# Attention's transfers in another order and shape: parts behind pack loads, loads of 16 rows, sums by 128 rows, the ratio in odd rounds

## The chip, the cores and the metric

The kernel runs on one core of one Trainium2 chip. The metric is the device time of one execution in microseconds. Three runs of the kernel before gave 1302.8, 1307.99 and 1309.16 us; their median is 1307.99.

## The reference, cut to what matters

A Flamingo block of two layers works on `x` and a context, both 64 batches of 64 positions by 256. The change touches only the first step, cross attention along the feature axis with 8 heads:

```python
# xn = layernorm(x); q = xn, k = v = ctx, each (batch, 64, 256); a head has 8 of the 64 rows
qk = einsum('bhdq,bhdl->bhql', qh, kh) / sqrt(8)     # 256 x 256 for each of 512 (batch, head) pairs
ret = einsum('bhql,bhdl->bhdq', softmax(qk, -1), vh)
x = x + tanh(g_xattn[0]) * gamma * ret
```

Behind it come a ternary feed-forward layer, a decayed scan over the context that is reduced to one row for each batch, and a routed feed-forward layer with 8 experts, each added to `x`.

## The kernel before, in words

The work is laid out by hand: every engine has its own program, and semaphores order them. `TILES` is 32; a tile holds two batches (128 rows of `x`), and so 16 pairs of batch and head. Attention runs through the 32 tiles, and then `tokens` runs the rest in 8 chunks of 4 tiles.

For one tile T, attention does this:

- POOL cuts the context and the normalized `x` into three bf16 parts each (`split`, six parts in all, `parts`), so that products in bf16 keep the precision of fp32. It also makes the rates of the normalization, which ACT applies (`normalize`), and DVE the statistics.
- SP stores the parts to a scratch in DRAM (`store_parts`, lines 151 and 152, two buffers) and loads them back in the layout that the score products want (`load_pack`, line 165): a pack has 48 rows for each of two batches (row 24 to 47 and 0 to 23 come by a load each), a key side and a query side, and there are five pack slots. Query-side and key-side rows pair each part of one with each part of the other that counts.
- PE makes the scores twice. The first time (line 468) only their maxima are wanted, which DVE reduces out of PSUM (line 426). POOL cuts the maxima into two parts, PE turns them (line 481), ACT copies them out (`copy_maxima`, line 352), and SP moves them into two further rows of the pack (`load_maxima`, line 171), so that the second product (line 463, 50 rows) gives the scores less their maxima. ACT takes the exponential (line 377).
- PE multiplies the exponentials with the values (line 497); ACT copies the sums and denominators out (`copy_pv`). For each pair of tiles SP stores the sums to DRAM (`store_pv`, line 180, two stores), gathers the denominators (line 184), and DVE inverts them. The inverses go out (`store_inverse`), POOL having multiplied the gain in, and sums and inverses come back in the layout of `x` (`load_ratio`, lines 199 and 202). POOL multiplies the two and adds them to `x` (`add`).

PE runs 43 heads (`LEAD`) ahead with the first product. Three PSUM banks take the second product and the turned maxima in one ring; a place in it is free when ACT has read what stood there three places earlier (`wait_for_place`).

The order on SP is one list for all transfers (`sync`), a round m for each tile. It issues from one queue in this order: the maxima of tile m+1; in even rounds the inverses; the pack of tile m+4; in even rounds the ratio and the store of sums; the parts of tile m+5; in even rounds the values of the next pair; in odd rounds up to m = 21 the rows of `x` and of the context. An instruction that waits holds everything behind it. A pack load waits for the store of its parts to land, and a store of parts for POOL's parts and for the pack load that read the same scratch buffer. ACT issues eight loads of weights of its own, one a tile from tile 4 on, two of them of 1 MB.

At the start DVE writes ones into the query side of the five packs (`ones`, 128x2048), between them the statistics of the first tiles and the gain, which waits for ACT's tanh, and then the constants of the decay, before its first maximum.

Of the kernel before, what the change touches and what calls it, by code (L numbers as in the profile page):

```python
# [64 lines left out]
def attention(nc, t, ctx):  # L65

    with ExitStack():
# [67 lines left out]
        def sync(sp):  # L135
# [9 lines left out]
            def store_parts(T):  # L145
                u = T % 2
                sp.wait_ge(sem("parts"), 2 * T + 2)
                if T >= 2:
                    sp.wait_ge(sem(f"pack_in{(T - 2) % SLOTS}"), 64 * ((T - 2) // SLOTS + 1))
                done = sem(f"parts_out{u}")  # L150
                sp.dma_start(parts_dram[u, 1:7].rearrange("t r l -> r t l"), parts[:, u, :, :]).then_inc(done, 16)
                sp.dma_start(parts_dram[u, 0:8:7].rearrange("t r l -> r t l"), parts[:, u, 0:6:5, :]).then_inc(done, 16)

            def load_pack(T):
                u, s = T % 2, T % SLOTS
                sp.wait_ge(sem(f"parts_out{u}"), 32 * (T // 2 + 1))
                at_least(sp, sem("s2_head"), PER_TILE * (T - SLOTS + 1))
                if T < SLOTS:
                    sp.wait_ge(sem("pack_ones"), T + 1)
                terms = parts_dram[u].rearrange("t (d b r) l -> b t d (r l)", d=DH, b=2)  # L160
                for b in range(2):
                    for at, first, apart in ((0, 1, 3), (24, 0, 5)):
                        src = bass.AP(terms.tensor, terms[b, first].offset,
                                      [[P * D, 3], [2 * HEADS * D, DH], [apart * P * D, 2], [1, HEADS * D]])
                        sp.dma_start(pack[64 * b + at:64 * b + at + 24, s, :, :, :].rearrange("p k h l -> p k (h l)"), src  # L165
                                     ).then_inc(sem(f"pack_in{s}"), 16)
# [7 lines left out]
            def store_pv(j):  # L174
                u = j % 2
                sp.wait_ge(sem("pv_sb"), 4 * j + 4)
                if j >= 2:
                    sp.wait_ge(sem("num_in"), 16 * (j - 1))
                for w in range(2):
                    sp.dma_start(pv_dram[u, :, w], pv_sb[:, u, w, :, :].rearrange("p t l -> p (t l)")  # L180
                                 ).then_inc(sem(f"pv_out{u}"), 16)
                at_least(sp, sem("inverse"), j - 1)
                row = 14 * D
                sp.dma_start(den[:, u, :], bass.AP(t["second"], 8 * row + 6 * D + 4 * u * D, [[16 * row, 8], [1, 4 * D]])
                             ).then_inc(sem(f"den_in{u}"), 16)
# [9 lines left out]
            def load_ratio(j):  # L195
                u = j % 2
                sp.wait_ge(sem(f"pv_out{u}"), 32 * (j // 2 + 1))
                at_least(sp, sem("x_done"), j)
                sp.dma_start(num, t["num_dram"][u]).then_inc(sem("num_in"), 16)
                sp.wait_ge(sem(f"inverse_out{u}"), 16 * (j // 2 + 1))  # L200
                src = inverse_dram[u].rearrange("(r l) -> r l", l=2 * D).unsqueeze(0).to_broadcast([DH, 2 * HEADS, 2 * D])
                sp.dma_start(factor, src).then_inc(sem("factor_in"), 16)
# [9 lines left out]
            for m in range(-5, TILES):  # L212
                j = m // 2
                if 0 <= m + 1 < TILES:
                    load_maxima(m + 1)
                if m % 2 == 0 and 0 <= j - 2:
                    store_inverse(j - 2)
                if 0 <= m + 4 < TILES:
                    load_pack(m + 4)
                if m % 2 == 0 and 0 <= j - 2:  # L220
                    load_ratio(j - 2)
# [6 lines left out]
                if 0 <= m + 5 < TILES:  # L228
                    store_parts(m + 5)
# [9 lines left out]
        def gpsimd(pool):  # L239
# [3 lines left out]
            def split(T, k, src):  # L243
                u, done, order = T % 2, sem("split"), 2 * T + 1 - k
                hi, mid, lo = (parts[:, u, 5 - i if k else i, :] for i in range(3))
# [60 lines left out]
            def add(j):  # L306
                rows = x[:, 2 * j:2 * j + 2, :].rearrange("p t l -> p (t l)")
                pool.wait_ge(sem("num_in"), 16 * (j + 1))
# [6 lines left out]
            for m in range(-5, TILES - 2):  # L315
# [15 lines left out]
                if m % 2 == 1 and 0 <= back:  # L331
                    add(back)
# [4 lines left out]
        def scalar(act):  # L337
# [16 lines left out]
            def copy_pv(U):  # L354
# [3 lines left out]
                if j >= 2:  # L358
                    act.wait_ge(sem(f"pv_out{j % 2}"), 32 * (j // 2))
                    act.wait_ge(sem(f"den_in{j % 2}"), 16 * (j // 2))  # L360
# [11 lines left out]
            for i in range(HEADS_ALL):  # L372
# [11 lines left out]
                if at == 15 and m + 2 < TILES:  # L384
                    copy_maxima(m + 2)
# [4 lines left out]
        def vector(dve):  # L390
# [19 lines left out]
            for T in range(2):  # L410
                statistics(T)
            dve.wait_ge(sem("tanh"), 1)
            nc.vector.tensor_tensor(t["gain0"][:, :], t["tanh"][:, 0:1], t["g"][:, 4:5], ALU.mult).then_inc(sem("gain0"), 1)
            ones(2)
            for T in range(2, 5):
                statistics(T)
            ones(3)
            ones(4)
# [21 lines left out]
        def tensor(pe):  # L440
            pe.wait_ge(sem("identb"), 1)

            def step(i):

                j, r = i + LEAD, None
                if j < HEADS_ALL:
# [3 lines left out]
                    if at == 0:  # L450
                        pe.wait_ge(sem(f"pack_in{T % SLOTS}"), 64 * (T // SLOTS + 1))
# [88 lines left out]
def tokens(nc, t, ctx):  # L540

    with ExitStack():
# [326 lines left out]
        def _(act):  # L869
# [137 lines left out]
            for q in range(4):  # L1007
                a_high(0, q)
            spread(0)
# [676 lines left out]
def program(nc, a, out):  # L1686
    with ExitStack() as ctx:
# [68 lines left out]
        t["parts_dram"] = nc.dram_tensor("parts_scratch", (2, 8, P, D), BF16, kind="Internal").ap()  # L1756
        pv_dram = nc.dram_tensor("pv_scratch", (2, 8, 2, 2 * DH, 2 * D), F32, kind="Internal").ap()
        t["pv_dram"] = pv_dram
        t["num_dram"] = [pv_dram[u].rearrange("r u k l -> k (r u) l")[0:DH] for u in range(2)]
# [76 lines left out]
```

## Time and profile before

| | us |
|---|---|
| median of three runs | 1307.99 |
| the profiled execution, device time | 1310.58 |
| its span, first to last instruction | 1308.9 |
| last copy of maxima in attention, from the span's start | 403.28 |

The profile's page gives for the whole span PE 91% busy, DVE 75%, ACT 54%, POOL 47%, and the lines of attention among the costliest groups: line 426 on DVE with 256 instructions, 299.5 us; line 377 on ACT with 512, 280.7 us; lines 463 and 468 on PE with 1024 each, 178.2 and 177.6 us; line 497 on PE with 2048, 171.2 us. The DMA engines moved 172 to 207 GB/s in the first ten of 40 slices of the span (32.7 us each), and mostly less than 45 after the fifteenth. Of the chain of work that ended last, 10% of the span is DMA, nearly all of it the store of parts.

Such shares mix stages with different limits, so the rows below are taken stage by stage: where an engine starts late, what it waited for, and when the transfer was issued that it waited for. A transfer has a row on SP's queue when it is issued; the row's duration is the time that the issue took, not the transfer's.

### The profile page before, as it was taken

How to read it: one execution, taken by the hardware profiler on the slowest of the kernel's cores; microseconds unless marked ns; L12 is line 12 of the kernel's file. 1: busy time of each engine (PE TensorE's matmuls, PEld its weight loads, DVE VectorE, ACT ScalarE, POOL GpSimd, SP SyncE). 2: the span in 40 equal slices, each digit the busy share in tenths (PEclk: the TensorE clock that was granted, in tenths of full speed). 3: DMA queues.
4: the chain of work that ended last, by engine and by line, in shares of the span. 5: the costliest groups of instructions: out<-in, count | busy, mean ns of one | idle time of the engine just before them, and what ended most of it. 6: DMA issues, size and time to landing. Idle time of an engine off the chain costs nothing.

```text
span 1308.9 us, 23821 instructions
## 1 busy us (share of the span) xinstructions
PE 1189.1 (91%) x8650; PEld 564.4 (43%) x8724; DVE 982.0 (75%) x1816; ACT 710.8 (54%) x1226; POOL 616.0 (47%) x872
## 2 busy tenths in 40 slices
PE   0787888888889879999999999999999999999999
PEld 0232332333333434464454445446446446446445
DVE  6997797998989677875885785696687687677444
ACT  1387787888888737436425534624633643643220
POOL 6454666666643324623642651651561472353241
PEclk9998897999999969999999999999999999999999
DMA  6667777677663421001100100100100100010000
GB/s 172 179 181 206 192 207 195 206 195 196 177 164 126 141 64 25 25 1 33 33 1 25 41 1 25 42 1 17 30 20 17 25 25 17 17 33 1 18 1 17
DMA packets 103788, 101.05 MB, mean 77 GB/s; under 512 B 41719, under 2 KB 80632, under 8 KB 103416
## 3 DMA queue, kind: packets, MB, share of 16 engines
q1 hardware_dynamic: 102662, 96.89, 26.6%
q10 hardware_dynamic: 1010, 2.63, 0.8%
q8 instruction: 70, 1.15, 0.4%
q14 instruction: 46, 0.38, 0.1%
HBM read 60.70 MB, written 30.41 MB: 70 GB/s over the span
## 4 chain that ended last, share of the span: by engine, by line
PE 48%; DVE 24%; DMA 10%; issue 5%; SPq 5%; ACT 4%; POOL 4%; ACTq 0%; DVEq 0%; POOLq 0%
PE bank L1403 37%; DMA parts_scratch<-second 9%; DVE neg_max L426 6%; DVE sm L1024 4%; DVE st L1029 2%; PE bank L463 2%; PE bank L1494 2%; SPq L165 2%; ACT d L941 2%; POOL sm L768 1%; PE bank L497 1%; PE bank L1539 1%; PE bank L1514 1%; DVE main L1040 1%; DVE main L1047 1%
## 5 line engine op out<-in xcount | busy, mean ns | idle before, releaser
L1403 PE MATMUL bank<-main,area 128*128 128x512 bf16 x1983 | 445.7, 379 | 7.6 <-DVE main L1040 4.0
L426 DVE TENSOR_REDUCE neg_max<-bank 128x4 f32<-128x1024 f32 x256 | 299.5, 1212 | 48.2 <-PE bank L468 47.5
L377 ACT ACTIVATE main<-bank 128x512 f32<-128x512 f32 x512 | 280.7, 604 | 66.0 <-PE bank L463 62.0
L1403 PEld LDWEIGHTS bank<-main,area 128*128 128x128 bf16 x2016 | 196.1, 98 | 248.5 <-DVE main L1040 9.9
L463 PE MATMUL bank<-area 50*128 50x256 bf16 x1024 | 178.2, 282 | 48.6 <-DVE neg_max L426 16.4
L468 PE MATMUL bank<-area 48*128 48x256 bf16 x1024 | 177.6, 293 | 37.7 <-DMA area<-parts_scratch 22.1
L1403 PE MATMUL bank<-second,area 128*128 128x512 bf16 x826 | 198.2, 386 | 7.7 <-ACT main L878 3.4
L878 ACT ACTIVATE main<-bank 128x512 f32<-128x512 f32 x112 | 66.7, 596 | 222.9 <-PE bank L1403 222.9
L779 POOL TENSOR_TENSOR main<-main,second 128x512 f32<-128x512 f32 x56 | 72.7, 1298 | 215.0 <-issue 135.5
L497 PE MATMUL bank<-main,area 128*32 128x256 f32 x2048 | 171.2, 408 | 0.3 <-ACT main L377 0.3
L1040 DVE TENSOR_TENSOR main<-main,bank 128x512 f32<-128x512 f32 x112 | 76.9, 687 | 112.4 <-ACT main L878 111.3
L463 PEld LDWEIGHTS bank<-area 50*128 50x128 bf16 x1024 | 68.2, 96 | 187.9 <-DVE neg_max L426 75.0
L1403 PEld LDWEIGHTS bank<-second,area 128*128 128x128 bf16 x864 | 83.2, 99 | 105.5 <-ACT main L878 8.1
L784 POOL TENSOR_TENSOR main<-main,second 128x512 f32<-128x512 f32 x56 | 89.0, 1589 | 59.6 <-DVE main L1040 59.6
L1403 PE MATMUL bank<-area,main 128*128 128x256 bf16 x864 | 102.8, 273 | 0.0
L1403 PEld LDWEIGHTS bank<-area,main 128*128 128x128 bf16 x864 | 82.3, 98 | 18.1 <-issue 6.7
L468 PEld LDWEIGHTS bank<-area 48*128 48x128 bf16 x1024 | 66.6, 97 | 50.2 <-issue 24.2
L941 ACT ACTIVATE d<-x,sm 128x256 f32<-128x256 f32 x64 | 33.2, 590 | 98.6 <-POOL sm L772 98.6
L790 POOL TENSOR_TENSOR main<-main 128x512 f32<-128x512 f32 x56 | 81.6, 1457 | 4.4
L1047 DVE TENSOR_TENSOR main<-main 128x512 bf16<-128x512 f32 x56 | 68.9, 1230 | 0.4
L497 PEld LDWEIGHTS bank<-main,area 128*32 128x32 f32 x2048 | 41.5, 110 | 58.1 <-issue 50.9
L811 POOL TENSOR_SCALAR hq<-h 128x1024 bf16<-128x1024 f32 x32 | 33.5, 1046 | 66.3 <-DVE h L1137 66.3
(174 smaller groups left out, 1514.0 us busy)
## 6 DMA issues: line engine op xcount, KB each, us to landing
area<-parts_scratch SPq DMA_DIRECT2D x128, 192.0 KB
parts_scratch<-second SPq DMA_DIRECT2D x32, 384.0 KB, 5.1
pv_scratch<-second SPq DMA_DIRECT2D x32, 256.0 KB
parts_scratch<-second SPq DMA_DIRECT2D x32, 128.0 KB, 7.2
area<-in_values_dram SPq DMA_DIRECT2D x16, 256.0 KB, 5.7
area<-pv_scratch SPq DMA_DIRECT2D x16, 256.0 KB
area<-inverse_scratch SPq DMA_DIRECT2D x16, 256.0 KB
h<-summaries SPq DMA_DIRECT2D x32, 128.0 KB
```

The source lines that it names most:

```text
L377: nc.scalar.activation(probs[:, i % PROBS, :, :].rearrange("p a q -> p (a q)"), s2[:, place_of_head[i] % 3, :], ACT.Exp, scale=SCALE).then ...
L426: nc.vector.tensor_reduce(neg_max[:, T % 2, :, h, :], s1[:, 2 * (n % 2):2 * (n % 2) + 2, :].rearrange("p b (m l) -> p b m l", m=2), AX.X, ...
L463: last = nc.tensor.matmul(s2[:, r % 3, k * D:(k + 1) * D], second[rows2, 1, k * P:(k + 1) * P], second[rows2, 0, :], start=True, stop=True)
L468: last = nc.tensor.matmul(s1[:, 2 * (n % 2) + b1, k * D:(k + 1) * D], first[rows1, 0, k * P:(k + 1) * P], first[rows1, 1, :], start=True, ...
L497: last = nc.tensor.matmul(pv[32 * j:32 * j + 32, u, :], vT[:, T % 2, a, b, h, :], probs[:, (4 * k + 2 * e + b) % PROBS, a, :], start=(g == ...
L779: nc.gpsimd.tensor_tensor(w0[:, f % 2, :], gated[:, o % 2, :], rw_rows[:, 0, :], ALU.mult).then_inc(sem("weighted"), 1)
L784: nc.gpsimd.tensor_tensor(w1[:, f % 2, :], gated[:, o % 2, :], rw_rows[:, 1, :], ALU.mult).then_inc(sem("weighted"), 1)
L790: nc.gpsimd.tensor_tensor(wc[:, f % 2, :], w0[:, f % 2, :], w1[:, f % 2, :], ALU.add).then_inc(sem("mixed"), 1)
L878: nc.scalar.activation(sil[:, o % 2, :], X[:, 2 * (f % 2), :], ACT.Silu).then_inc(sem("silu"), 1)
L1040: nc.vector.tensor_tensor(gated[:, o % 2, :], sil[:, o % 2, :], X[:, 2 * (f % 2) + 1, :], ALU.mult).then_inc(sem("gated"), 1)
L1047: nc.vector.tensor_tensor(gc_lo[:, f, :], wc[:, f % 2, :], gc_hi[:, f, :], ALU.subtract).then_inc(sem("gc_lo"), 1)
L1403: last = mm(out, lhs[a], rhs[b], start=start and i == k == 0, stop=stop and 3 * i + k == n - 1, skip_group_check=True)
```

## The change

The parts of a tile are stored in six blocks and a seventh that repeats the last, instead of six and a repeat at either end, and POOL writes them in another order. A pack comes in six loads of 16 rows instead of four of 24. The store of sums is one transfer of 128 rows of 4 KB instead of two whose DRAM side is 8 blocks of 16 rows of 2 KB; the ratio's sums come back in two loads, one for each half of the rows. In SP's rounds the pack load now follows the maxima at once, and the store of parts follows the pack load; the inverses, ratio and sums come behind. The ratio moves to odd rounds (from round 28 on it stays in even ones), and POOL's addition a round later. ACT copies the maxima after head 14 of a tile instead of 15. DVE writes the ones of packs 2 to 4 before it waits for the tanh. Before the first `spread` ACT waits until the sums are stored. Counts of semaphores that follow from this are left out here.

```diff
@@ -146,10 +146,10 @@
                 if T >= 2:
-                    sp.wait_ge(sem(f"pack_in{(T - 2) % SLOTS}"), 64 * ((T - 2) // SLOTS + 1))
+                    sp.wait_ge(sem(f"pack_in{(T - 2) % SLOTS}"), 96 * ((T - 2) // SLOTS + 1))
                 done = sem(f"parts_out{u}")
-                sp.dma_start(parts_dram[u, 1:7].rearrange("t r l -> r t l"), parts[:, u, :, :]).then_inc(done, 16)
-                sp.dma_start(parts_dram[u, 0:8:7].rearrange("t r l -> r t l"), parts[:, u, 0:6:5, :]).then_inc(done, 16)
+                sp.dma_start(parts_dram[u, 0:6].rearrange("t r l -> r t l"), parts[:, u, :, :]).then_inc(done, 16)
+                sp.dma_start(parts_dram[u, 6], parts[:, u, 5, :]).then_inc(done, 16)
@@ -159,10 +159,10 @@
                 for b in range(2):
-                    for at, first, apart in ((0, 1, 3), (24, 0, 5)):
+                    for at, first, apart in ((0, 1, 2), (16, 1, 3), (32, 0, 5)):
                         src = bass.AP(terms.tensor, terms[b, first].offset,
-                                      [[P * D, 3], [2 * HEADS * D, DH], [apart * P * D, 2], [1, HEADS * D]])
-                        sp.dma_start(pack[64 * b + at:64 * b + at + 24, s, :, :, :].rearrange("p k h l -> p k (h l)"), src
+                                      [[2 * HEADS * D, 2 * DH], [apart * P * D, 2], [1, HEADS * D]])
+                        sp.dma_start(pack[64 * b + at:64 * b + at + 16, s, :, :, :].rearrange("p k h l -> p k (h l)"), src
                                      ).then_inc(sem(f"pack_in{s}"), 16)
@@ -175,10 +175,9 @@
                 if j >= 2:
-                    sp.wait_ge(sem("num_in"), 16 * (j - 1))
-                for w in range(2):
-                    sp.dma_start(pv_dram[u, :, w], pv_sb[:, u, w, :, :].rearrange("p t l -> p (t l)")
-                                 ).then_inc(sem(f"pv_out{u}"), 16)
+                    sp.wait_ge(sem("num_in"), 32 * (j - 1))
+                sp.dma_start(pv_dram[u].rearrange("r k w l -> (r k) (w l)"), pv_sb[:, u, :, :, :].rearrange("p w t l -> p (w t l)")
+                             ).then_inc(sem(f"pv_out{u}"), 16)
                 at_least(sp, sem("inverse"), j - 1)
@@ -194,9 +193,10 @@
                 u = j % 2
-                sp.wait_ge(sem(f"pv_out{u}"), 32 * (j // 2 + 1))
+                sp.wait_ge(sem(f"pv_out{u}"), 16 * (j // 2 + 1))
                 at_least(sp, sem("x_done"), j)
-                sp.dma_start(num, t["num_dram"][u]).then_inc(sem("num_in"), 16)
+                for w in range(2):
+                    sp.dma_start(num[w:P:2, :], t["num_dram"][u][:, w]).then_inc(sem("num_in"), 16)
                 sp.wait_ge(sem(f"inverse_out{u}"), 16 * (j // 2 + 1))
@@ -213,11 +213,13 @@
                     load_maxima(m + 1)
+                if 0 <= m + 4 < TILES:
+                    load_pack(m + 4)
+                if 0 <= m + 5 < TILES:
+                    store_parts(m + 5)
                 if m % 2 == 0 and 0 <= j - 2:
                     store_inverse(j - 2)
-                if 0 <= m + 4 < TILES:
-                    load_pack(m + 4)
-                if m % 2 == 0 and 0 <= j - 2:
+                if 0 <= j - 2 and (m % 2 == 1 and m < TILES - 4 or m % 2 == 0 and m >= TILES - 4):
                     load_ratio(j - 2)
@@ -225,8 +227,6 @@
                     store_pv(j - 1)
-                if 0 <= m + 5 < TILES:
-                    store_parts(m + 5)
                 if m % 2 == 0 and 0 <= j + 1 < TILES // 2:
@@ -242,7 +242,7 @@
                 u, done, order = T % 2, sem("split"), 2 * T + 1 - k
-                hi, mid, lo = (parts[:, u, 5 - i if k else i, :] for i in range(3))
+                hi, mid, lo = (parts[:, u, i, :] for i in ((5, 4, 3) if k else (1, 2, 0)))
                 nc.gpsimd.tensor_copy(hi, src).then_inc(done, 1)
@@ -328,8 +328,8 @@
                     rate(m + 6)
-                if m % 2 == 1 and 0 <= back:
-                    add(back)
+                if m % 2 == 0 and 0 <= back - 1 or m == TILES - 3:
+                    add(back - (m % 2 == 0))
                 if m == 28:
@@ -381,7 +381,7 @@
                     act.dma_start(dst, src).then_inc(prep("early"), 16)
-                if at == 15 and m + 2 < TILES:
+                if at == 14 and m + 2 < TILES:
                     copy_maxima(m + 2)
@@ -409,13 +409,13 @@
                 statistics(T)
+            ones(2)
+            ones(3)
+            ones(4)
             dve.wait_ge(sem("tanh"), 1)
             nc.vector.tensor_tensor(t["gain0"][:, :], t["tanh"][:, 0:1], t["g"][:, 4:5], ALU.mult).then_inc(sem("gain0"), 1)
-            ones(2)
             for T in range(2, 5):
                 statistics(T)
-            ones(3)
-            ones(4)
             t["decayed"](dve)
@@ -1006,6 +1006,8 @@
                 a_high(0, q)
+            for u in range(2):
+                act.wait_ge(att(f"pv_out{u}"), 16 * TILES // 4)
             spread(0)
@@ -1753,10 +1755,10 @@
         t["summ_dram"] = nc.dram_tensor("summaries", (NB, HEADS, D), F32, kind="Internal").ap()
-        t["parts_dram"] = nc.dram_tensor("parts_scratch", (2, 8, P, D), BF16, kind="Internal").ap()
-        pv_dram = nc.dram_tensor("pv_scratch", (2, 8, 2, 2 * DH, 2 * D), F32, kind="Internal").ap()
+        t["parts_dram"] = nc.dram_tensor("parts_scratch", (2, 7, P, D), BF16, kind="Internal").ap()
+        pv_dram = nc.dram_tensor("pv_scratch", (2, 8, 2 * DH, 2, 2 * D), F32, kind="Internal").ap()
         t["pv_dram"] = pv_dram
-        t["num_dram"] = [pv_dram[u].rearrange("r u k l -> k (r u) l")[0:DH] for u in range(2)]
+        t["num_dram"] = [pv_dram[u].rearrange("r k w l -> k w r l")[0:DH] for u in range(2)]
         t["inverse_dram"] = nc.dram_tensor("inverse_scratch", (2, 2 * HEADS * 2 * D), F32, kind="Internal").ap()
```

## Rows read from the trace of the kernel before

**Rows 1.** Windows: stretch, us, busy of five engines, PEclk, DMA share, GB/s
```profile
66.00:88.00 22.00, 19.88 (x272) 7.33 (x267) 19.83 (x21) 19.86 (x41) 12.27 (x30) 1.00 0.66 181
```
**Rows 2.** Timeline of ACT, two lines: start us, us, engine, line, out<-in, count
```profile
74.39 1.75 ACT L377 ACTIVATE main<-bank 128x512 f32<-128x512 f32 x3
76.03 0.25 ACT L352 COPY neg_rows<-bank 64x128 bf16<-64x128 bf16 x1
86.78 0.25 ACT L352 COPY neg_rows<-bank 64x128 bf16<-64x128 bf16 x1
119.80 0.25 ACT L352 COPY neg_rows<-bank 64x128 bf16<-64x128 bf16 x1
136.13 0.25 ACT L352 COPY neg_rows<-bank 64x128 bf16<-64x128 bf16 x1
147.27 0.25 ACT L352 COPY neg_rows<-bank 64x128 bf16<-64x128 bf16 x1
162.42 0.25 ACT L352 COPY neg_rows<-bank 64x128 bf16<-64x128 bf16 x1
195.88 0.25 ACT L352 COPY neg_rows<-bank 64x128 bf16<-64x128 bf16 x1
210.80 0.25 ACT L352 COPY neg_rows<-bank 64x128 bf16<-64x128 bf16 x1
403.28 0.25 ACT L352 COPY neg_rows<-bank 64x128 bf16<-64x128 bf16 x1
```
**Rows 3.** Timeline of SP's queue before the first long step
```profile
105.58 7.68 SPq L152 DMA_DIRECT2D parts_scratch<-second  x1
118.12 3.32 SPq L165 DMA_DIRECT2D area<-parts_scratch  x4
```
**Rows 4.** Timeline of SP's queue, two rounds late in attention
```profile
356.14 1.55 SPq L165 DMA_DIRECT2D area<-parts_scratch  x4
370.48 0.41 SPq L151 DMA_DIRECT2D parts_scratch<-second  x1
379.22 1.56 SPq L165 DMA_DIRECT2D area<-parts_scratch  x4
```
**Rows 5.** Timeline of PE around one copy of the maxima (idle, releaser)
```profile
75.13 0.27 PE L463 MATMUL bank<-area 50*128 50x256 bf16 x1 [0.28 <-DVE neg_max L426]
75.45 0.64 PE L497 MATMUL bank<-main,area 128*32 128x256 f32 x8
76.43 0.27 PE L463 MATMUL bank<-area 50*128 50x256 bf16 x1 [0.33 <-ACT neg_rows L352]
```
**Rows 6.** Waits, 66 to 403 us: engine, line, releaser: us, times, longest
```profile
PE bank L463 <- ACT neg_rows L352: 9.2, 26, 0.7
POOL area L296 <- DMA area<-in_values_dram: 33.1, 9, 9.4
```
**Rows 7.** Timeline of DVE at the start
```profile
14.21 0.34 DVE L413 TENSOR_TENSOR gain<-tanh,g 128x1 f32<-128x1 f32 x1 [7.76 <-ACT tanh L366]
19.55 0.18 DVE L397 BATCH_NORM_AGGREGATE mean_var<-stat 128x2 f32<-128x6 f32 x1 [1.07 <-POOL rstd L270]
22.24 1.76 DVE L406 MEMSET area<- 128x2048 bf16 x1 [0.38 <-issue]
27.72 3.47 DVE L426 TENSOR_REDUCE neg_max<-bank 128x4 f32<-128x1024 f32 x3
```
**Rows 8.** Timeline of PE at the start
```profile
22.09 1.04 PE L468 MATMUL bank<-area 48*128 48x256 bf16 x8 [22.09 <-DMA area<-parts_scratch]
```
**Rows 9.** Timeline of POOL, end of one tile's parts
```profile
80.21 0.67 POOL L252 TENSOR_TENSOR second<-rest,second 128x256 bf16<-128x256 f32 x1
```
**Rows 10.** Windows in which one kind of transfer moves alone: packs, then sums
```profile
381.00:384.00 3.00, 2.67 (x40) 0.94 (x34) 2.29 (x3) 2.31 (x5) 2.24 (x3) 1.00 0.76 172
389.20:392.20 3.00, 2.58 (x35) 0.99 (x37) 2.79 (x3) 2.68 (x6) 0.23 (x4) 1.00 0.52 197
```
**Rows 11.** DMA issues: out<-in, queue, count, KB each
```profile
main<-in_L_ffn_w_dram ACTq DMA_DIRECT2D x2, 1024.0 KB
```

More of the change, by code:

```diff
@@ L307, in add @@
                 rows = x[:, 2 * j:2 * j + 2, :].rearrange("p t l -> p (t l)")
-                pool.wait_ge(sem("num_in"), 16 * (j + 1))
+                pool.wait_ge(sem("num_in"), 32 * (j + 1))
                 pool.wait_ge(sem("factor_in"), 16 * (j + 1))
@@ L358, in copy_pv @@
                 if j >= 2:
-                    act.wait_ge(sem(f"pv_out{j % 2}"), 32 * (j // 2))
+                    act.wait_ge(sem(f"pv_out{j % 2}"), 16 * (j // 2))
                     act.wait_ge(sem(f"den_in{j % 2}"), 16 * (j // 2))
@@ L450, in step @@
                     if at == 0:
-                        pe.wait_ge(sem(f"pack_in{T % SLOTS}"), 64 * (T // SLOTS + 1))
+                        pe.wait_ge(sem(f"pack_in{T % SLOTS}"), 96 * (T // SLOTS + 1))
                     if b1 == 0:
```

## The prediction, made before the change was built or run

> **What bounds the kernel now.** I read the windows first, then the order of one recurring instruction, then the waits, and last the chain of waits inside single tiles. Attention takes the first 403 us of a 1308.9 us span; the diff touches nothing behind it but one wait. In an undisturbed stretch all four engines are nearly full: PE 19.88, DVE 19.83 and ACT 19.86 of 22 us, with the DMA engines at 0.66 [rows 1]. There no engine is the limit alone; the limit is the loop in which they hand work on.
>
> ACT's copy of the turned maxima (line 352) happens once a tile, so its starts are the clock of the stage [rows 2]. 76.03 to 86.78 is a tile of 10.75 us, 136.13 to 147.27 one of 11.14; good tiles alternate between the two, 10.945 on average. From 76.03 to 403.28 there are 28 steps, 327.25 us; at 10.945 they would be 306.5. So 20.8 us are lost, and three steps hold most of it: 119.80 to 136.13 (16.33), 147.27 to 162.42 (15.15) and 195.88 to 210.80 (14.92), which over 10.75 are 5.58 + 4.40 + 4.17 = 14.15 us.
>
> Those are late transfers. At 105.58 SP needs 7.68 us to issue the second parts store, because the queue before it is full, and the pack load that waits for it starts at 118.12 [rows 3]. Late in the stage SP's own loop takes 379.22 - 356.14 = 23.08 us for two rounds [rows 4], where compute needs 21.89: the transfers are the slower loop, and the lead of five pack slots is being eaten. The store issued at 370.48 lies behind 512 KB of ratio and 512 KB of sums; the next load waits for it until 379.22, 8.7 us.
>
> Inside a good tile one wait recurs: PE stands 0.33 us for ACT's copy of the maxima [rows 5], 26 times, 9.2 us in all [rows 6]. ACT does that copy behind three exponentials that start at 74.39 [rows 2]. PE had ended its value products by 76.09 and starts at 76.43.
>
> **The change, part by part.** The sum is against the profiled run's own 1310.58 us (span 1308.9 and 1.7 around it), which lies 2.6 above the median of the three runs shown, 1307.99.
>
> *The copy of the maxima one exponential earlier.* Today three exponentials of about 0.55 us stand before it; then two. It is done by about 75.75 instead of 76.28, so PE starts when its products end, 76.43 - 0.33 = 76.10. The next maximum on DVE and everything behind it in the loop moves by the same 0.33. 28 tiles give 28 x 0.33 = 9.2 us. If DVE or ACT closes the loop instead it is 0; below nothing, the last exponential is pushed 0.25 us a tile, 7 us, if ACT decides. I take 9, because the wait is a row and what ACT delays is needed only three places later in the ring of banks.
>
> *The memsets of packs 2 to 4 earlier.* DVE stands 7.76 us for the tanh at 14.21, and later does the memsets of packs 3 and 4 at 20.1 and 22.24 in front of the decay constants and the first maximum, 27.72 [rows 7]. Three memsets at 1.76 and 0.38 between them are 6.4 us and fit into the 7.76. The constants then start when the last statistics end, 19.73 instead of 24.0, and the first maximum comes at 27.72 - 4.27 = about 23.5. PE's first matmul is at 22.09 [rows 8], so 5.0 is the most. Gain 4.2; 0 if pack 1 or 2 lands late. Pack 2's store now precedes the 1 MB of blanks, which helps.
>
> *Transfers.* Per tile SP issues six pack loads instead of four: 1.55 / 4 = 0.39 each [rows 4], 0.8 us more; per pair of tiles one more load for the ratio and one store fewer for the sums. That lies inside time in which SP waits. The parts shrink from 512 to 448 KB.
>
> The store of parts moves up, past inverse, ratio and sums. Pool has the parts ready at 80.21 + 0.67 = 80.88, 4.85 us after ACT's copy [rows 9]; SP will then have spent about 1.3 on the maxima and 2.3 on the pack, so it waits on Pool some 1.2 us a round. Behind that wait stand inverse, sums and values in even rounds, ratio and rows in odd ones. Values are the ones that matter: Pool already stands 33.1 us for them [rows 6]. In even rounds they now follow 512 KB of sums but no ratio, are issued some 8 us into the round and are wanted 16 us into it: no new wait. The ratio is a round later, and so is Pool's addition.
>
> Only the pack and the store itself then lie before a store: 768 KB at 172 GB/s [rows 10] are 4.6 us, 448 KB at 197 are 2.3, so a store issued at 4.9 lands about 10.5 us into its round, just when the next pack wants it (10.4 + 1.3). The transfer loop falls under the compute loop, and the stalls go. Bounds: 0 (they only move) to 20.8. I take 15, nearest to the three stalls of 14.15, less about 2 us that I leave in: the 2 MB of weights on ACT's queue [rows 11] still fall into tiles 4 and 5.
>
> Does the new shape speed up the transfer itself? While packs alone move, the DMA share is 0.76, 172 GB/s; while the sums alone move, it is 0.52 at 197 [rows 10]. Twelve and eight of sixteen engines, that is; 14.3 GB/s an engine for packs, 24.6 for sums. The Trainium skill (DMA: Bandwidth & Descriptors, "Why a DMA increments its semaphore by 16 and not by 1") says a copy runs on the largest number up to 16 that divides the slowest dimension of both sides. By that rule, which the two shares bear out, loads of 16 rows and the store of 128 rows use all sixteen, while the ratio's halves stay on eight.
>
> But pack engines run at 58% of the others' rate, so something other than the count of engines holds them. The Trainium skill (SBUF — State Buffer, "Door 1: The DMA port swizzle") says bandwidth follows the ports that the partitions reach, four partitions to a port. By that rule 16 partitions reach four ports where 24 reach six, and this edit is a loss; no row here settles it. By the first rule alone the sum below stays as it is, since compute then sets the pace; by the second it is the rival of 1327.
>
> I take the pack's time as unchanged, 4.6 us, between 2.0 (sixteen engines at 24.6 GB/s) and 6.9 (two thirds of 172 GB/s).
>
> The wait before `spread` is for sums stored some 50 us before: nothing.
>
> Sum: 9 + 4.2 + 15 - 2 = 26.2 us. 1310.6 - 26.2 = **1284**.
>
> **Rivals.**
> *Half of it.* The copy and the start give 13, but the stalls in 105 to 215 us stay at half, since weights, rows and ratio still meet there (odd rounds now hold ratio and rows, 1 MB beside pack and store): 1310.6 - 13 = 1297. For it: DVE and PE were late in those tiles for bytes, not only for order. Against it: the late stores stood behind a full queue that the new order empties.
> *The loads of 16 rows are slower (the other side).* If a pack's rate goes with the rows that one load reaches, it falls to 115 GB/s and a pack takes 6.9 us, 2.3 more a tile. The old loop was 23.08 / 2 = 11.54 a tile; less 0.7 for sums on sixteen engines (half of 512 KB at 197 GB/s, per pair 1.3 us) and 0.7 for order and smaller parts it becomes 12.4, against 11.69 on average now: 28 x 0.75 = 21, less 4.2 at the start and nothing for the copy, since compute waits: 1327. It decides from where pack plus the rest passes 11.7 us a tile, a pack above about 6.2 us. For it: 14.3 against 24.6 GB/s an engine. Against it: several short loads may overlap better than a few long ones. The Trainium skill's page SBUF — State Buffer, "Door 1: The DMA port swizzle", speaks for this rival.
> *The stalls move.* SP, held at the store by Pool, sends values and ratio later; Pool and ACT then stall where PE did, and DVE closes the loop as before. The start alone remains, 1306.
>
> **Numbers.** Forecast 0.60 (by itself 1276 to 1293), half 0.16, slower loads 0.14, stalls moved 0.10. The range 1274 to 1308 leaves out the slower loads and little of the rest. A measurement can tell about 0.5%, 6.5 us, from no change: faster 0.77, same 0.09, slower 0.14.
>
> **What would show it.** Copies of line 352's kind at 10.4 and 10.8 us steps, none over 13; PE's wait for ACT's copy gone or under 2 us; the first maximum at about 23.5; pack-only stretches at a share near 1.0 with more than 172 GB/s. Wrong if steps of 12 us run through the stage and PE waits for pack loads (slower loads), if Pool's wait for values grows beyond 33 us (stalls moved), or if the copy's wait goes and the step stays 10.75.

## The result, and the profile after it

| | before | after | after, rows of a load three apart |
|---|---|---|---|
| median, us (lowest to highest, runs) | 1307.99 (1302.8 to 1311.14, 9) | 1297.05 (1293.54 to 1301.48, 9) | 1279.94 (1276.12 to 1281.28, 5) |
| ratio to before, 95% interval | | 0.9919 [0.9899, 0.9939] | 0.978 [0.9763, 0.9798] |
| profiled execution, us (span) | 1310.58 (1308.9) | 1295.4 (1293.7) | 1276.58 (1274.8) |
| last copy of the maxima, us | 403.28 | 385.82 | 368.54 |

The change made the kernel 10.9 us faster by the medians, where I forecast 24 (1284); 1297 lies inside the range, at the time that I gave for my rival "half of it". The third column is the first experiment, one line away from the change. The two profiled executions of before and after lie on opposite sides of their medians, so what follows accounts for 15.2 us of span, not 10.9. A good step below is a tile without a stall; what the stalls lose is the time of the last 28 steps over 28 good ones.

The clock of the stage first, as in [rows 2]: the timeline of ACT after the change, its copies of the maxima.

```profile
71.16 0.25 ACT L352 COPY neg_rows<-bank 64x128 bf16<-64x128 bf16 x1
81.52 0.25 ACT L352 COPY neg_rows<-bank 64x128 bf16<-64x128 bf16 x1
...
123.70 0.25 ACT L352 COPY neg_rows<-bank 64x128 bf16<-64x128 bf16 x1
138.85 0.27 ACT L352 COPY neg_rows<-bank 64x128 bf16<-64x128 bf16 x1
...
171.73 0.25 ACT L352 COPY neg_rows<-bank 64x128 bf16<-64x128 bf16 x1
187.74 0.25 ACT L352 COPY neg_rows<-bank 64x128 bf16<-64x128 bf16 x1
...
385.82 0.27 ACT L352 COPY neg_rows<-bank 64x128 bf16<-64x128 bf16 x1
```

A good tile is 10.36 us (71.16 to 81.52) and the next 10.73, on average 10.545 where it was 10.945: over 28 steps 11.2 us won. The first of these copies comes at 71.16 instead of 76.03: 4.9 won. But 71.16 to 385.82 is 314.66 us, and 28 good steps would be 295.3: 19.4 are still lost, in steps such as 123.70 to 138.85 (15.15) and 171.73 to 187.74 (16.01). Before it was 20.8. So the stalls gave 1.4 of the 15 that I took. The sum is 17.5, of which 2.3 are lost again behind the last copy (907.9 us to the end against 905.6); I did not follow those.

The waits from 66 to 400 us, two of before and then those of after, against [rows 6]: engine, line, releaser, total us, times, longest.

```profile
PE bank L463 <- DMA area<-parts_scratch: 7.0, 6, 2.0
PE bank L463 <- DMA area<-neg_rows: 3.9, 1, 3.9
```
```profile
POOL area L296 <- DMA area<-in_values_dram: 17.9, 10, 2.6
PEld bank L463 <- DMA area<-neg_rows: 11.6, 6, 4.2
PE bank L463 <- DMA area<-neg_rows: 8.6, 5, 3.7
POOL area L310 <- DMA area<-inverse_scratch: 5.0, 3, 2.4
PE bank L463 <- ACT neg_rows L352: 0.2, 1, 0.2
```

PE's wait for ACT's copy is gone (0.2 for 9.2), and GpSimd's (POOL's) wait for the values is about halved (17.9 for 33.1). PE no longer waits for packs (7.0 before). It waits more for the maxima to come back from their own small DMA, 8 KB each: five times, 8.6 us, where before it was once, 3.9. One chain of waits of after, from 144 us on, shows how this comes about: start, us, what.

```profile
144.28 0.38 SPq L151
144.70 10.15 DMA parts_scratch<-second
...
162.84 0.71 SPq L171
163.59 12.47 DMA area<-neg_rows
176.12 0.60 PE bank L463 x2
```

This store of parts needs 10.15 us to land, where I worked with 5.6 (issued at 4.9, landed at 10.5 of its round). It is a slow one: the median for its larger piece is 5.4, and was 5.1 before. The 8 KB of maxima issued at 162.84 need 12.47. Ahead of them on the same queue stand the pack, the parts, the ratio and the rows, all issued from 154.86 on, 2240 KB; that these hold the maxima up is read from that order, and no run moves the maxima to another queue. And the stretch windows of the stage, as in [rows 1], for before and for after:

```profile
60.00:360.00 300.00, 258.88 (x3298) 93.92 (x3294) 258.48 (x270) 248.10 (x510) 184.48 (x411) 0.95 0.71 192
```
```profile
60.00:360.00 300.00, 265.11 (x3426) 94.88 (x3422) 267.40 (x278) 256.98 (x532) 189.15 (x419) 0.96 0.91 197
```

The DMA engines are busy for 0.91 of the time instead of 0.71 and move 197 GB/s instead of 192. They are busy longer for nearly the same bytes.

A stall costs more than its wait. Windows of after around the one at 172 us (PE's busy time is the second number, the granted clock the third from the end):

```profile
168.00:172.40 4.40, 3.93 (x53) 1.37 (x49) 4.37 (x6) 4.03 (x9) 1.79 (x4) 1.00 1.02 123
172.40:176.10 3.70, 0.04 (x4) 0.00 (x0) 0.12 (x1) 0.09 (x1) 3.40 (x6) 0.69 0.95 237
176.10:178.00 1.90, 1.88 (x16) 0.63 (x16) 1.21 (x1) 1.24 (x3) 0.42 (x1) 0.50 0.70 242
178.00:180.00 2.00, 2.00 (x20) 0.62 (x18) 1.24 (x2) 0.93 (x2) 1.41 (x3) 0.50 0.34 114
180.00:182.00 2.00, 1.79 (x24) 0.62 (x18) 1.25 (x2) 1.72 (x4) 0.72 (x2) 0.83 0.52 136
```

PE does nothing for 3.7 us and then works some 4 us at a granted clock of 0.50, the lower of its two levels (1.2 GHz). The step is 16.01, 5.3 over a good one, for a wait of 3.7; I take the rest for the cost of the lower clock, which no run here separates.

### The profile page after: what moved, and what is told of

It reads as the page before. It is cut to its first block, busy times and chain, and to the rows that moved or that the text cites. A ratio compares the mean times of both kernels' runs of the same rounds, so it can differ in the third digit from the quotient of the medians.

```text
span 1293.7 us, 23886 instructions
## 1 busy us (share of the span) xinstructions
PE 1185.3 (92%) x8650; PEld 561.8 (43%) x8724; DVE 980.2 (76%) x1816; ACT 709.2 (55%) x1226; POOL 618.8 (48%) x872
## 4 chain that ended last, share of the span: by engine, by line
PE 51%; DVE 24%; DMA 8%; issue 6%; ACT 5%; POOL 5%; SPq 2%; ACTq 0%; DVEq 0%; POOLq 0%
PE bank L1405 37%; DVE neg_max L426 7%; DMA parts_scratch<-second 4%; DVE sm L1026 4%; DMA area<-neg_rows 3%; PE bank L463 3%; PE bank L497 2%; DVE st L1031 2%; PE bank L1496 2%; POOL sm L768 2%; ACT d L941 2%; SPq L165 1%; PE bank L1541 1%; PE bank L1516 1%; DVE main L1042 1%
```

## Experiments

The theory: the order of the transfers is good, but loads that write 16 neighbouring rows of SBUF are slow, whatever number of engines carries them. The rivals: the bytes or the order are the trouble; or the gain of the compute edits was never there.

**Rows of a load three apart** (label spread3). The same 16-row loads, the same bytes, each load now filling every third row of its block of 48; the terms in a pack are only permuted, alike for queries and keys.

```diff
-  pack[64 * b + at:64 * b + at + 16, s, ...]
+  pack[64 * b + at // 16:64 * b + 48:3, s, ...]
```

> The kernel after, with one line changed: each load of 16 rows goes to every third row of the pack's 48 instead of to 16 neighbours. Same engines, bytes, order and count of loads. Theory 'neighbours': 16 neighbouring rows share too few ways into the memory, so sixteen engines move a pack no faster than twelve did; spread rows lower the DMA share from about 0.93 to under 0.85 in 120 to 360 us, the lost time in attention falls from 19 us to under 8, and the run takes 1283 to 1289 us. Theory 'order': the stalls come from what is queued before the maxima and the values (ratio and rows of x in one round); nothing changes, 1294 to 1301 us.

Measured 1279.94 us, ratio 0.978 [0.9763, 0.9798]: 28 us faster than before and 17 faster than the change. Its one wait of a compute engine for a load, its window and two of its copies:

```profile
POOL area L296 <- DMA area<-in_values_dram: 3.5, 3, 1.7
```
```profile
60.00:360.00 300.00, 271.74 (x3626) 98.23 (x3624) 281.20 (x290) 270.15 (x560) 195.26 (x438) 0.99 0.77 201
```
```profile
69.35 0.25 ACT L352 COPY neg_rows<-bank 64x128 bf16<-64x128 bf16 x1
...
368.54 0.27 ACT L352 COPY neg_rows<-bank 64x128 bf16<-64x128 bf16 x1
```

The DMA share falls from 0.91 to 0.77 at 201 GB/s, PE waits for no transfer, and 69.35 to 368.54 is 299.2 us, 3.9 over 28 good steps. The stalls lose 3.9 where before it was 20.8: 16.9 won, where I had forecast 15. On SP's queue the pack load hardly waits any more for the parts to land, here for after and then for spread3:

```profile
SPq L165 <- DMA parts_scratch<-second: 24.9, 16, 3.1
SPq L165 <- DMA parts_scratch<-second: 4.3, 4, 1.8
```

The median landing of the larger store of parts falls from 5.4 to 3.7 us, though nothing in that store changed.

**Loads of 24 neighbouring rows in the new order** (label rows24, timed again as rows24_again). The pack in four loads and the eight-block layout of the parts, both as before the change; the rest as changed.

```diff
-  for at, first, apart in ((0, 1, 2), (16, 1, 3), (32, 0, 5)):
+  for at, first, apart in ((0, 1, 3), (24, 0, 5)):
...
-      pack[64 * b + at:64 * b + at + 16, s, ...]
+      pack[64 * b + at:64 * b + at + 24, s, ...]
```

> The kernel after, but packs in four loads of 24 rows with the layout of parts of before (eight blocks stored instead of seven); order, store of sums, ratio, copy of the maxima and memsets as after. Theory 'neighbours': 24 rows have half as many ways again, so the pack's share returns to 0.76 while it moves alone, and what the order gives shows: 1283 to 1291 us. Theory 'order': the shape of the loads is not what stalls, 1295 to 1302 us, a little slower for the eighth block.

Measured 1292.48 us, ratio 0.9881 [0.9862, 0.9899], with runs from 1281.55 to 1294.95, too wide to read by itself; its profile is of the fastest of the five.

**The compute edits alone** (label compute_only). The kernel before with the copy at 14 and the memsets moved; all transfers as before.

```diff
-  if at == 15 and m + 2 < TILES:
+  if at == 14 and m + 2 < TILES:
```

> The kernel before with only the copy of the maxima one exponential earlier and the memsets of packs 2 to 4 ahead of the gain; all transfers as before. If these two are the whole gain of the change: tiles of 10.36 and 10.73 us between stalls, first maximum at about 23.6 us, stalls still about 20 us or a little more since the transfers' loop of 23 us a pair is now further from compute's 21.1; 1294 to 1300 us. If the transfers' new order carries a part of the gain, this one stays at 1300 to 1306 us.

Measured 1300.98 us, ratio 0.9944 [0.9922, 0.9966]. Its waits from 66 to 400 us and two of its copies:

```profile
POOL area L296 <- DMA area<-in_values_dram: 38.3, 11, 4.9
PE bank L463 <- DMA area<-parts_scratch: 16.4, 8, 4.3
PE bank L463 <- ACT neg_rows L352: 0.2, 1, 0.2
```
```profile
71.50 0.25 ACT L352 COPY neg_rows<-bank 64x128 bf16<-64x128 bf16 x1
...
396.98 0.27 ACT L352 COPY neg_rows<-bank 64x128 bf16<-64x128 bf16 x1
```

The good steps are 10.36 and 10.73 here too, but the copies that begin the stalls come sooner and the stalls are longer: one step is 17.03 us. From 71.50 to 396.98 are 325.48 us, 30.2 over 28 good steps, where before the stalls lost 20.8. Only 7 us of the 16 that step and start are worth reach the end: the transfers, which are as before, don't keep up, and PE's wait for packs grows from 7.0 to 16.4.

**The transfers alone, as changed** (label transfers_only). The change without the two edits just named (the diff the other way round).

> The kernel after without the earlier copy of the maxima and without the earlier memsets; all changes to the transfers stay. If order and shape cancel each other: 1305 to 1311 us, tiles of 10.75 and 11.14 us, stalls near 20 us, DMA share 0.85 to 0.95. If the transfers are better by themselves: 1294 to 1302 us with stalls under 10 us.

Measured 1306.04 us, ratio 0.9976 [0.9962, 0.9991]: 1.9 us. Order and shape together, which I thought worth 15 us, are worth nearly nothing without the compute edits (and 3.9 by medians with them, 1300.98 against 1297.05); PE's wait for the copy is back, 9.0 us in 25 pieces.

**The shapes by themselves** (label bench). Behind the last store of the changed kernel ten groups of seven loads, each group waited for before the next, all from the same rows of the scratch, 8 KB a row.

```diff
+  for i, (first, apart, rows) in enumerate(shapes):
+      for k in range(7):
...
+          dst = t["area"][first:first + apart * (rows - 1) + 1:apart, 4096 * k:4096 * k + 4096]
+          sp.dma_start(dst.rearrange("p (k l) -> p k l", k=2), src).then_inc(sem("bench"), 16)
+      sp.wait_ge(sem("bench"), 112 * (i + 1))
```

> The kernel after, and behind its last store ten groups of seven loads, each group alone, from the parts' scratch with rows of 2 x 4 KB as a pack has them: 24 and 16 neighbouring rows, 16 rows three apart, 24 two apart, 16 eight apart, 8 sixteen apart, 8 twelve apart, 4 neighbours, 4 rows 32 apart, 4 rows four apart. If only the number of engines counts (24.6 GB/s each, 12, 16, 16, 12, 16, 8, 8, 4, 4, 4 of them): 295, 390, 390, 295, 390, 197, 197, 98, 98, 98 GB/s. If rows that are close to each other disturb each other: the two groups of 8 are equal, and 4 rows 32 apart are as fast as 4 rows four apart. The Trainium skill (SBUF - State Buffer, Door 1: The DMA port swizzle) gives another pattern: four neighbours share a port, rows 32 apart share one too, so the groups reach 6, 4, 8, 8, 8, 4, 8, 1, 2 and 4 ports, which at about 26 GB/s each are 157, 105, 208, 208, 208, 105, 208, 26, 52 and 105 GB/s at most; by it the two groups of 8 differ twofold and the three groups of 4 go as 1 : 2 : 4.

The run took 1380.19 us, the added loads included. It is a single run. Windows around the ten groups, in this order: 24 neighbouring rows, 16 neighbouring, 16 three apart, 24 two apart, 16 eight apart, 8 sixteen apart, 8 twelve apart, 4 neighbouring, 4 apart by 32, 4 apart by 4; the last two numbers are the DMA share and GB/s.

```profile
1295.60:1304.40 8.80, 0.00 (x0) 0.00 (x0) 0.00 (x0) 0.00 (x0) 0.00 (x0) 0.50 0.72 156
1306.20:1314.00 7.80, 0.00 (x0) 0.00 (x0) 0.00 (x0) 0.00 (x0) 0.00 (x0) 0.50 0.95 118
1316.70:1323.30 6.60, 0.00 (x0) 0.00 (x0) 0.00 (x0) 0.00 (x0) 0.00 (x0) 0.50 0.88 139
1326.10:1335.50 9.40, 0.00 (x0) 0.00 (x0) 0.00 (x0) 0.00 (x0) 0.00 (x0) 0.50 0.66 147
1337.40:1342.10 4.70, 0.00 (x0) 0.00 (x0) 0.00 (x0) 0.00 (x0) 0.00 (x0) 0.50 0.64 195
1344.10:1348.50 4.40, 0.00 (x0) 0.00 (x0) 0.00 (x0) 0.00 (x0) 0.00 (x0) 0.50 0.38 103
1350.60:1355.60 5.00, 0.00 (x0) 0.00 (x0) 0.00 (x0) 0.00 (x0) 0.00 (x0) 0.50 0.30 92
1356.70:1364.00 7.30, 0.00 (x0) 0.00 (x0) 0.00 (x0) 0.00 (x0) 0.00 (x0) 0.50 0.24 31
1366.90:1370.90 4.00, 0.00 (x0) 0.00 (x0) 0.00 (x0) 0.00 (x0) 0.00 (x0) 0.50 0.17 56
1373.00:1377.80 4.80, 0.00 (x0) 0.00 (x0) 0.00 (x0) 0.00 (x0) 0.00 (x0) 0.50 0.16 48
```

A pack is 96 rows of 8 KB, 786 KB. By these rates, as an estimate, it takes 6.7 us at 118 GB/s, 5.0 at 156 (the old shape), 5.7 three apart and 4.0 eight apart. GB/s divided by 16 times the share is the rate of a busy engine: 16 neighbours 7.8 GB/s, three apart 9.9, eight apart 19.0; 4 neighbours 8.1, the spread fours 20.6 and 18.8. So sixteen engines that write neighbouring rows do less together than twelve (24 rows, 13.5 each), and four neighbouring rows show the same with hardly any traffic. That shows the shape of 16 neighbours as slow in isolation. But the bench does not rank the kernels: alone, 24 neighbours (156) move more than 16 rows three apart (139), and in the kernel they are the slower ones, as the next pair shows.

The Trainium skill (SBUF — State Buffer, "Door 1: The DMA port swizzle") says that DMA bandwidth goes with the number of ports that the partitions reach. The trace agrees for 16 neighbours against spread rows (118 against 139 and 195 GB/s) but not in all: by the table in that section 16 rows three apart and 16 eight apart reach eight ports each, and they moved 139 and 195; 24 neighbours reach six and 24 two apart reach eight, and they moved 156 and 147. Nor do the two groups of 8 differ twofold, as the expectation worked out by the Trainium skill's rule: they moved 103 and 92.

**24 rows two apart** (label rows24s2, timed again as rows24s2_again). As rows24, its loads interleaved.

```diff
-  for at, first, apart in ((0, 1, 3), (24, 0, 5)):
+  for at, first, apart in ((0, 1, 3), (1, 0, 5)):
...
-      pack[64 * b + at:64 * b + at + 24, s, ...]
+      pack[64 * b + at:64 * b + 48:2, s, ...]
```

> The kernel after with packs in four loads of 24 rows, each to every second row of 48 (before: 24 neighbours, which gave 1292.5 us). If it is the memory's ways and not the number of engines that holds the packs: the DMA share in 120 to 360 us falls from 0.77 to below 0.72 and the run takes 1278 to 1285 us on twelve engines, as 16 rows three apart did on sixteen (1279.9). If twelve engines are the limit: 1290 to 1295 us.

Measured 1280.79 us, ratio 0.9788 [0.9764, 0.9811]. The bench, which ran beside it, gave no advantage to 24 rows two apart; so both 24-row kernels were timed once more, side by side:

> The changed kernel with each pack in four loads of 24 neighbouring rows and the eight-block layout of the parts, as before the change: a second timing, beside the next kernel. Its first timing was 1292.5 us with runs from 1281.6 to 1295, and 24 rows two apart took 1280.8. But loads of 24 rows measured alone behind the last store moved 158 GB/s when the rows were neighbours and 148 when they were two apart. If the distance of the rows counts for 24 rows as well: 1290 to 1295 here against 1279 to 1283 for the next. If only the load of 16 neighbouring rows is slow: both within 4 us of each other, 1280 to 1287, and the first timing fell on the slow side of a wide scatter.

> The same with the 24 rows of a load two apart: 1279 to 1283 if its first timing repeats (1280.8); the difference from the kernel before it in this list is the question, as told there: 8 to 14 us if the distance counts for loads of 24 rows, under 4 if it doesn't.

Measured 1290.84 (1288.01 to 1292.17, ratio 0.9844 [0.9808, 0.9881]) against 1280.81 (1276.93 to 1281.92, 0.9772 [0.9737, 0.9808]). The 10 us repeat. Of the neighbours, the stage's window, SP's wait for the parts and two copies of the maxima; then, of the rows two apart, the window and the wait:

```profile
60.00:360.00 300.00, 266.53 (x3443) 95.25 (x3438) 268.36 (x278) 257.45 (x532) 189.16 (x421) 0.96 0.79 203
```
```profile
SPq L165 <- DMA parts_scratch<-second: 28.0, 20, 3.3
```
```profile
70.11 0.25 ACT L352 COPY neg_rows<-bank 64x128 bf16<-64x128 bf16 x1
...
384.01 0.28 ACT L352 COPY neg_rows<-bank 64x128 bf16<-64x128 bf16 x1
```
```profile
60.00:360.00 300.00, 271.96 (x3612) 98.05 (x3609) 280.55 (x289) 269.50 (x558) 195.25 (x434) 0.99 0.71 206
```
```profile
SPq L165 <- DMA parts_scratch<-second: 6.5, 5, 1.8
```

In the stage the neighbours keep the DMA engines at a share of 0.79 for 203 GB/s and those two apart at 0.71 for 206. With the neighbours, the loads of the kernel before in the new order, the stalls still lose 18.6 us (313.9 from 70.11 to 384.01), as in the change (19.4); with rows two apart it is 4.9. Not every execution shows it: the profile of the first timing, at 1281.55, loses 5.6, but the other ten of eleven executions with 24 neighbours took 1288 us or more. Why the advantage of rows two apart doesn't show when the loads run alone stays open; one guess, not tried, is that it takes other transfers beside them.

**Spread loads without the compute edits** (label spread_nocompute). As spread3 with the copy back at 15 and the memsets back.

> All of the transfers' change with 16 rows three apart, but the copy of the maxima and the memsets as in the kernel before. This is what the transfers bring when the shape is right: tiles of 10.75 and 11.14 us, lost time under 5 us (before: 20.8), so about 15 us less than before: 1291 to 1295 us. If the gain of 28 us came from compute alone once transfers keep up, it is nearer to before, 1298 to 1304 us.

Measured 1295.86 us, ratio 0.9892 [0.987, 0.9915]. Against spread3 the compute edits are worth 16 us by medians here, 15 by the ratios to before (28 steps of 10.94 instead of 10.545 are 11.1, the start 4.7, by the first copies at 41.20 and 36.49), about all of what the trace shows, and not the 7 of compute_only.

**Spread loads in the old order** (label spread_oldorder). As spread3 with SP's round, the round of the ratio and GpSimd's addition as before.

> 16 rows three apart, sums by 128 rows, copy and memsets as after, but the order of SP's rounds and POOL's addition as before (inverses, pack, ratio in even rounds, sums, parts last). Theory: shape alone is not enough, since a store behind ratio and sums still lands late: 1285 to 1295 us, lost time 5 to 12 us. Rival: with packs fast the order counts for nothing: 1278 to 1283 us.

Measured 1295.4 us, ratio 0.9894 [0.9875, 0.9913]: the order is worth 15 us once the loads are fast. Two runs split it. One puts only the ratio back into the even rounds (spread_even), one only the store of the parts back to the end of the round (spread_partslate).

```diff
-  if 0 <= j - 2 and (m % 2 == 1 and m < TILES - 4 or m % 2 == 0 and m >= TILES - 4):
+  if m % 2 == 0 and 0 <= j - 2:
       load_ratio(j - 2)
...
-  if m % 2 == 0 and 0 <= back - 1 or m == TILES - 3:
-      add(back - (m % 2 == 0))
+  if m % 2 == 1 and 0 <= back:
+      add(back)
```

> The changed kernel with each load of 16 rows going to every third row, and with the ratio's loads back in the even rounds and GpSimd's addition back in the odd ones; the parts stay stored behind the pack's loads. The kernel with the spread loads and the whole new order took 1280 us, that with the whole old order 1295, so the order is worth 15 us; this run and the next split it. Theory A (the place of the parts' store is what counts: with the old order SP waited 28.6 us in 15 pieces for the parts to land before it could load a pack, with the new one 4.3 in 4): 1280 to 1284 here, SP's waits for the parts under 10 us, ACT's copies of the maxima 10.4 or 10.7 us apart but for one or two. Theory B (the even rounds are overfull, as I predicted): 1289 to 1296, with steps over 12 us in the even rounds and GpSimd waiting more than 20 us for the values, as in the run of the whole old order (29.6).

```diff
-  if 0 <= m + 5 < TILES:
-      store_parts(m + 5)
   if m % 2 == 0 and 0 <= j - 2:
       store_inverse(j - 2)
...
       store_pv(j - 1)
+  if 0 <= m + 5 < TILES:
+      store_parts(m + 5)
```

> The changed kernel with each load of 16 rows going to every third row, and with the parts stored late in SP's round, behind the pv's store, as before; the ratio stays in the odd rounds. Theory A (the place of the parts' store counts): 1291 to 1296, SP waiting more than 20 us for the parts to land. Theory B (the even rounds count): 1280 to 1284, SP's waits for the parts under 10 us. If both of these two runs come out at 1285 to 1290 the order's 15 us are shared between its two parts.

Measured 1297.47 (ratio 0.9909 [0.9875, 0.9943]) and 1292.89 (0.9865 [0.9828, 0.9902]). Neither theory had this: each half undone alone loses most of the order's gain or all of it (17 and 13 us of 15, by medians). The waits from 66 to 400 us, of spread_even and then of spread_partslate, GpSimd's or PE's and SP's:

```profile
POOL area L296 <- DMA area<-in_values_dram: 59.3, 12, 8.6
...
SPq L165 <- DMA parts_scratch<-second: 15.3, 10, 4.9
SPq L202 <- DMA inverse_scratch<-inverse: 9.8, 10, 3.9
```
```profile
PE bank L463 <- DMA area<-parts_scratch: 13.8, 13, 2.5
...
SPq L165 <- DMA parts_scratch<-second: 32.8, 18, 5.1
```

The main wait differs, though GpSimd waits for values in the second kernel too (27.3 us, not shown). With the ratio in the round in which its inverse is stored, SP stands for that store (9.8 us, ten times), and sums and values are issued behind it: GpSimd waits 59.3 us for values. With the parts stored last, SP stands 32.8 us for them to land before it may load a pack, and PE waits for the packs.

## Why the prediction was wrong, point by point

**The step that failed** is "The transfer loop falls under the compute loop, and the stalls go", priced at 15 us. The stalls fell by 1.4; with the rows spread, by 16.9. The runs show three faults in it and in the sum.

- "I take the pack's time as unchanged, 4.6 us": it rose. Alone, by the rates of bench, the new shape takes 6.7 us where the old takes 5.0. I had two rules that pulled opposite ways and took a value between them, though the low rate of a pack engine, 14.3 GB/s against 24.6 for the sums [rows 10], spoke against more engines. In the kernel this is worth some 5 to 10 us: the old loads in the new order took 1292.48 and 1290.84 (ratios 0.9881 and 0.9844) against 1297.05 (0.9919).
- An unchanged pack would not have been enough. In those two timings the medians stay above 1284, though the interval of the second reaches 0.9808 and 1284 is 0.9817. In the profile of the second the stalls lose 18.6 us, and SP stands 28.0 us for parts to land. The landing of the store "just when the next pack wants it" came true only where the rows of a load are spread (SP's wait 4.3 and 6.5 us).
- The 9 us of the copy and the 15 of the stalls were added as if one did not touch the other. I priced the stalls by what they lose beside two tiles of 21.89 us; with the earlier copy two tiles take 21.09, and transfers that don't keep up lose more. compute_only shows it, in one profiled execution: with the old transfers the stalls grow from 20.8 to 30.2.

**The copy of the maxima** (9.2): right as a gain of the good step, and a little small, 11.2. PE's wait fell from 9.2 to 0.2 us and the good step from 10.945 to 10.545. compute_only shows its condition: what the loop gains is handed over only as far as transfers follow.

**The memsets** (4.2): right. Two lines of DVE's timeline after the change, against [rows 7]:

```profile
14.21 0.34 DVE L416 TENSOR_TENSOR gain<-tanh,g 128x1 f32<-128x1 f32 x1 [1.34 <-ACT tanh L366]
...
23.63 9.14 DVE L426 TENSOR_REDUCE neg_max<-bank 128x4 f32<-128x1024 f32 x8 [0.54 <-PE bank L468]
```

The idle time before the gain is 1.34 instead of 7.76, and the first maximum comes at 23.63, forecast about 23.5.

**The order of the transfers** (the reason given for the 15): right as mechanism, shown by spread3 against spread_oldorder, 15 us. With the old loads and the compute edits it gave some 9 to 10 us by medians (1300.98 in compute_only against 1292.48 and 1290.84, the store of sums and the ratio's halves being changed with it) and left 18.6 us of stalls. And I had priced the parts' store as the main thing and the ratio as a detail; both are needed.

**The weights on ACT's queue** (2 us left in): with spread rows they cost nothing that can be seen: ACT issues them from 96.66 us on, one a tile, and the steps of the copies there are 10.36 to 10.73. The 3.9 that are left come later, in steps such as 13.81 (239.58 to 253.39). In the change itself they are not separated from the slow packs.

**The rival of slower loads** (1327) had the slower pack, but not what came of it. Its threshold, "a pack above about 6.2 us", is not shown: 6.7 alone stalls and 5.7 (three apart) does not, but the old shape, 5.0 alone, stalls as well. Its loop of 12.4 us a tile, with 0.7 for order and smaller parts and nothing for the copy, did not come: 314.66 / 28 is 11.24, good tiles stay at 10.36 and 10.73 between stalls, and the copy and the start still gave 9 us beside slow packs (1306.04 in transfers_only against 1297.05). I gave it 0.14 because I thought several short loads might overlap better than a few long ones; bench has seven in flight, and 16 neighbours still move only 118 GB/s.

**The rival "half of it"** (1297) has the number by luck, from another cause: not bytes that meet in odd rounds, since spread3 moves the same bytes in the same rounds.

**The tests** that I had set for a wrong forecast were half right. The wait for the copy and the first maximum came as said. The test that failed was no step over 13 us (15.15 and 16.01); but PE stood for the small loads of maxima, not for the packs. And packs alone came to a share near 1.0, 0.95 in bench, but at 118 GB/s instead of more than 172.

## What to carry to other kernels

When a load is cut into pieces, look at which SBUF rows the pieces write at the same time, not only at how many engines carry them: here rows three apart instead of neighbours, the same bytes in the same number of loads, were worth 17 us. Time it inside the kernel: alone, the loads ranked otherwise. A rate per busy DMA engine far under that of another transfer in the same trace (14 against 25 GB/s) was the warning here that more engines need not help. And gains in two loops that hand work to each other don't simply add: the compute edits were worth 7 us with late transfers and 16 with transfers in time.

## What the runs showed that I had not expected

A small load with bulk ahead of it on its queue can be late: 8 KB took 12.47 us to arrive. The step with a wait of 3.7 us on PE was 5.3 longer, and the granted clock was 0.50 for about 4 us behind the wait. And the share of busy DMA engines is no measure of load by itself: 0.91 went with 197 GB/s and 0.77 with 201, and 0.79 at 203 still had 18.6 us of stalls.
